# The residual sum of a convolution block, with its keep flag, on POOL instead of DVE

### What is the reference?

```python
def _prune(x, thresh):
    amax = jnp.max(jnp.abs(x), axis=(2, 3), keepdims=True)
    return jnp.where(amax < thresh, jnp.zeros_like(x), x)
...
h = jax.nn.relu(_bn(h, bn2_g, bn2_b, bn2_m, bn2_v))
h = _prune(h, PW_THRESH)
...
x = x + _L0_conv_ref(_ln_c(x), ...)
t = _to_tokens(x)
t = t + _L0_ffn_ref(_ln_t(t), ...)     # router, top 1024 tokens of each expert, two products with GELU, scatter-add
x = _from_tokens(t, x)
```

### What does the change do?

The flag, the product with the flag and the sum leave DVE's stream. POOL makes the flag, multiplies `act2` in place by it, and adds `x_res` into `x1`, with the same waits as before and one more semaphore between product and sum. POOL does this between its setup and its first gather.

```diff
+        s_kpt = sem("act2_kept")
...
+            def step(pair, u):
+                on3, img3, q3, use3 = image(pair, u, 3)
+                if on3:
+                    pool.wait_ge(s_sg2, img3 + 1)
+                    pool.sem_inc(s_pool, 1)
+                    nc.gpsimd.tensor_scalar(keep2[:, 1:2], keep2[:, 0:1], 0.5 - HW, None, ALU.is_gt).then_inc(s_kp2, 1)
+                    pool.wait_ge(s_kp2, img3 + 1)
+                    pool.sem_inc(s_pool, 1)
+                    nc.gpsimd.tensor_scalar(act2[:, q3, :], act2[:, q3, :], keep2[:, 1:2], None, ALU.mult).then_inc(s_kpt, 1)
+                    pool.wait_ge(s_kpt, img3 + 1)
+                    pool.wait_ge(s_xres[q3], use3 * 16 + 16)
+                    if since(img3, 2):
+                        pool.wait_ge(s_t3, img3 * 2 - 2)
+                        pool.wait_ge(s_x1c[q3], use3 * 16)
+                    pool.sem_inc(s_pool, 1)
+                    nc.gpsimd.tensor_tensor(x1[:, q3, :], act2[:, q3, :], x_res[:, q3, :], ALU.add).then_inc(s_x1, 1)
+
+            steps(pool, step)
...
-                if on3:
-
-                    dve.wait_ge(s_sg2, img3 + 1)
-                    nc.vector.tensor_scalar(keep2[:, 1:2], keep2[:, 0:1], 0.5 - HW, None, ALU.is_gt).then_inc(s_kp2, 1)
-                    dve.wait_ge(s_kp2, img3 + 1)
-                    dve.wait_ge(s_xres[q3], use3 * 16 + 16)
-                    if since(img3, 2):
-                        dve.wait_ge(s_t3, img3 * 2 - 2)
-                        dve.wait_ge(s_x1c[q3], use3 * 16)
-                    nc.vector.scalar_tensor_tensor(x1[:, q3, :], act2[:, q3, :], keep2[:, 1:2], x_res[:, q3, :],
-                                                   ALU.mult, ALU.add).then_inc(s_x1, 1)
```

### What did one profiled run look like?

One profiled execution on the slowest core, in us unless ns is written; L12 is line 12 of the kernel. 1 busy time (PEld: TensorE's weight loads), 2 busy tenths in 40 slices (PEclk: granted clock), 3 DMA queues, 4 the chain that ended last, 5 costly groups with the idle time before them and its releaser, 6 DMA issues. The chain is left out here.

```text
span 533.8 us, 6516 instructions
## 1 busy us (share of the span) xinstructions
PE 369.8 (69%) x1532; PEld 225.0 (42%) x1532; DVE 320.2 (60%) x1059; ACT 271.6 (51%) x581; POOL 167.4 (31%) x153
## 2 busy tenths in 40 slices
PE   2989998999999976300026598895969596940575
PEld 1755665666566555200023344443434243410454
DVE  4578999999999886688865245463335220120354
ACT  3357888989889957766501336353334333400000
POOL 3000000000000000000017268787878888668000
PEclk9989999999999986555556799997979697995555
DMA  3413665454466333500002034452525343334898
GB/s 98 127 55 128 202 199 175 152 174 162 156 190 202 123 123 109 158 2 0 0 5 56 22 83 35 91 74 48 79 46 79 46 83 42 31 30 34 223 396 349
DMA packets 33957, 58.56 MB, mean 110 GB/s; under 512 B 5864, under 2 KB 18320, under 8 KB 33936
## 3 DMA queue, kind: packets, MB, share of 16 engines
q1 hardware_dynamic: 20016, 43.15, 25.4%
q0 software_dynamic: 11264, 8.66, 12.7%
q10 hardware_dynamic: 2656, 6.51, 3.2%
HBM read 28.02 MB, written 23.86 MB: 97 GB/s over the span
## 5 line engine op out<-in xcount | busy, mean ns | idle before, releaser
L377 POOL DMA_INDIRECT picked<-token_rows,gather_idx x64 | 61.9, 967 | 301.7 <-issue 289.9
L391 POOL DMA_INDIRECT moe_sum<-y_rows,scatter_idx x64 | 100.2, 1566 | 24.0 <-issue 23.4
L626 PE MATMUL psC<-x_pad,tap_diag 128*128 128x392 f32 x256 | 92.5, 505 | 8.8 <-ACT x_pad L522 8.8
L909 DVE SCALAR_TENSOR_TENSOR conv<-x_pad,taps_w,conv 128x784 f32<-128x784 f32 x64 | 66.1, 1032 | 0.2
L796 PE MATMUL psC<-hid,w 128*128 128x512 f32 x128 | 64.6, 662 | 1.3 <-issue 1.2
L626 PEld LDWEIGHTS psC<-x_pad,tap_diag 128*128 128x128 f32 x256 | 46.8, 192 | 40.1 <-ACT x_pad L522 7.9
L1190 DVE TENSOR_SCALAR y_T<-psC,b_T 128x256 f32<-128x256 f32 x32 | 14.0, 479 | 72.2 <-PE psC L796 72.1
L575 ACT ACTIVATE hid<-psB,b_T 128x512 f32<-128x512 f32 x32 | 22.0, 687 | 57.2 <-PE psB L787 35.7
L499 ACT ACTIVATE ln_tok<-psA,ln_sm 112x128 f32<-112x128 f32 x112 | 40.5, 459 | 2.7 <-DVE ln_sm L901 2.7
L796 PEld LDWEIGHTS psC<-hid,w 128*128 128x128 f32 x128 | 27.0, 217 | 33.7 <-issue 33.7
L787 PE MATMUL psB<-picked_T,w 128*128 128x512 f32 x64 | 35.6, 668 | 6.9 <-issue 6.8
(11 more groups left out here) (203 smaller groups left out, 655.0 us busy)
## 6 DMA issues: line engine op xcount, KB each, us to landing
token_rows<-rows SPq DMA_DIRECT2D x16, 416.5 KB, 3.0
x_in<-in_x_dram SPq DMA_DIRECT2D x16, 392.0 KB, 3.8
x_res<-in_x_dram SPq DMA_DIRECT2D x16, 392.0 KB, 4.5
moe_sum<-zero_rows SPq DMA_DIRECT2D x16, 392.0 KB, 5.0
x_all<-x SPq DMA_DIRECT2D x16, 392.0 KB, 2.9
out_dram<-act ACTq DMA_DIRECT2D x16, 392.0 KB, 5.8
w<-in_L_ffn_W_dram SPq DMA_DIRECT2D x16, 256.0 KB
ln_tok<-moe_sum SPq DMA_DIRECT2D x8, 392.0 KB, 5.7
```

The lines of the kernel that those rows point to most:

```text
L377: nc.gpsimd.indirect_dma_start(out=picked[:, q, b, :], out_offset=None, in_=rows_dram, in_offset=bass.IndirectOffsetOnAxis(ap=gather_idx[: ...
L391: nc.gpsimd.indirect_dma_start(out=y_dram, out_offset=bass.IndirectOffsetOnAxis(ap=scatter_idx[:, q, b:b + 1], axis=0), in_=y_rows[:, q, b ...
L626: ins = nc.tensor.matmul(psC[:, h, 0:HALF].rearrange("c (h w) -> c h w", w=W), tap_diag[:, n, :], x_pad_v[:, q, y0:y0 + LINES, dx:dx + W], ...
L909: return nc.vector.scalar_tensor_tensor(o, x_pad_v[:, q, y0 + dy:y0 + dy + lines, dx:dx + W], taps_w[:, PE_TAPS + n:PE_TAPS + n + 1], acc, ...
```

### How fast was the old version?

| | |
|---|---|
| time, median of 3 runs | 534.54 us (528.55 to 536.61) |
| time of the profiled execution | 535.84 us |
| its span | 533.8 us |
| PE busy | 369.8 us (69%) |
| DVE busy | 320.2 us (60%) |
| ACT busy | 271.6 us (51%) |
| POOL busy | 167.4 us (31%) |

### What happened to the run time?

The edit cost 5.4% of the run time.

The change makes the kernel slower: 562.26 us, the median of 10 runs (556.77 to 565.52), against 536.64 us before in 10 runs (528.55 to 538.04). The ratio is 1.054, with a 95% interval of 1.045 to 1.062; it is taken over the runs in the faster of two states that executions of one kernel show, and the medians of all runs give 1.048. The fastest run after the change is 18.7 us above the slowest before it. The forecast was 539 us, in a range of 527 to 546.

The account below looks back on a forecast made before the run. The pipeline over the images was taken as bound by a nearly full DVE, with short ACT and PE waits. Against 6 us of gain stood 7.5 us of loss, held somewhat likelier (0.55); it predicted 539 us, range 527 to 546.

Parts of the forecast that it names:

- a loss of 0.5 us an image: Pipeline over the images: DVE takes the second convolution half at about 135.7 instead of 135.21, 7.5 us over 15 images; chance 0.55.
- a gain of 0.4 us: Pipeline over the images: the engines don't hinder each other, 0.4 us kept an image, time about 529 us; chance 0.45.
- its two sums: Over 15 images: 7.5 us lost if DVE stands until POOL is done, or at best 6 us won if not.
- What bounds the stage: Pipeline over the 16 images: DVE nearly full, ACT and PE wait under 1 us an image, PE 0.85 us before the convolution.
- That the two engines get in each other's way: After DVE's row statistics: small operations with two SBUF inputs stand until POOL's sum is done, at about 135.2; chance 0.55.
- the size of the product: POOL's product with the flag, one input, 784 elements: put at 0.8 us, where a fill takes 0.73 at the least.
- That the sum is not urgent: The sum moved to POOL can come later, since PE turns it into rows only one step later.
- The gain: Taking 1.36 us off DVE keeps at best about 0.4 us an image, as DVE then needs PE's second convolution half.

### Why was the prediction wrong?

The forecast was 539 us: a loss of 0.5 us an image if the two engines hinder each other, a gain of 0.4 us if they don't. The figure itself is neither of its two sums. From the 534.5 us of the three runs then at hand, 7.5 us of loss give 542 and 6 us of gain 528.5; weighted with their chances, 0.55 and 0.45, they give about 536. The measured loss is about 26 us, 536.64 to 562.26, far outside all of them.

The main cause: POOL's sum, which reads two tiles of SBUF for 1.84 us, holds up a DVE operation that reads two SBUF inputs until it is done. That operation is the square (or the addition behind it) of the row moments. It takes 0.16 us before and 1.65 us after (median), it ends within 0.03 us of POOL's sum, and ACT's square root, the padded copy of the next image and PE's convolution wait behind it. With nothing changed but those two DVE operations, put ahead of the second convolution half so that they are over when POOL's sum starts, the kernel took 537.23 us instead of 562.26; the same reorder in the kernel before, without the move to POOL, is worth about 2 us (535.56 against 537.82). With flag and sum left on DVE and POOL doing the same work on tiles of its own, it took 566.55 us.

Point by point:

- **What bounds the stage**, the pipeline over the images, was right: DVE nearly full, PE and ACT with short pauses, and the chain from the row moments through ACT's root and the padded copy into the convolution. PE's pauses ahead of it went from 8.8 to 22.1 us, 13.3 of the 19.8 us lost between the first and the last flag.
- **That the two engines get in each other's way** was right for POOL's sum, and was given the larger chance (0.55). The held operation was not the one foreseen: the forecast had the first row moments held, ahead of the second convolution half, and the square behind that half was. The Trainium skill, "SBUF — State Buffer", section "Who interferes with whom", says that a VectorE instruction with two SBUF inputs contends with a GpSimd instruction that reads SBUF, and that the second to issue stands until the first is done. For POOL's sum the trace agrees: 0.16 us becomes 1.63 us, with both ends at 132.46 to 132.48.
- **The step that failed is the size of the product.** The prediction put POOL's product, with one input, at 0.8 us, from a fill of 896 elements in 0.834 us. It takes 2.26 us, longer than the sum (1.84 us, estimated at 1.7). A fill reads nothing, and so it was no bound from above for an operation that reads a tile and a scalar of each partition. By the forecast the sum ended 3.1 us behind the flag's start, 0.5 us behind the end of the second convolution half, for which DVE had to wait anyway; it ends 4.9 us behind it, with the held moment behind the convolution half instead of ahead of it. Worked out again with the measured sizes: the sum's end at 132.08 + 4.92 = 137.00 in the image that the prediction used, 0.17 us for the addition, and the root at 137.2 instead of 136.14, 1.1 us an image or 16 us in 15.
- That the hold alone does not cost the time, and that it matters where it falls, the kernel without POOL's product shows: it took 534.45 us. DVE is held there for 1.25 us (median), but PE ends the second half just then, so nobody misses the time. A product of the 0.8 us that the forecast gave it was not run.
- **That the sum is not urgent** was right for 15 images and wrong for the last, which the sum of terms left out. Behind it nothing else is in work: PE waits 2.98 us for POOL, and from the last flag to the search it is 13.21 us instead of 9.73. These 3.5 us stay in the run with the two DVE operations put ahead as well (13.22).
- **The clock** was not in the sum of terms either. Over the pipeline PE was granted 0.95 of its full clock before (40 to 218 us) and 0.90 after (40 to 241 us). After a pause of 2.03 us the eight matmuls of one convolution half took 4.59 us instead of 2.9, with 0.67 granted from 119.0 to 124.2 us, a mix of the two levels of 1.2 and 2.4 GHz. Whether the longer pauses are what lowered the clock was not tested apart. In all, the matmuls of the convolution took 4.9 us longer (97.4 against 92.5), and the 16 and 3.5 us above with these come to 24.4 us, where the spans differ by 23.5. How much of the 4.9 us lies on the path was not separated.
- **The gain**, that moving 1.36 us an image off DVE would win at most 0.4 us, held as an upper bound: with the hold out of the way the move wins 1.3 us in 15 images, 0.1 us each, and pays 3.5 at the end.

### What carries over to other kernels?

Before work goes to POOL, lay its operations, with the time POOL needs for that very kind of operation, over the other engine's timeline, and look which small operations of DVE with two SBUF inputs start inside a two-input operation of POOL: the smallest of them costs as much as what is left of POOL's. A hold is free where DVE would wait anyway, and in front of a chain it costs most of its length (here some 1.5 us of hold and 1.32 us of loss an image, PE's lower clock included). Here a change of the order on DVE was all that was needed. An operation that is off the critical path in the steady state is on it for the last item of a pipeline.

### What did the runs show of the hardware?

- POOL's product with one tile and a scalar of each partition, 128 x 784 in float32, took 2.26 us in all 16 images (2256 to 2261 ns); the sum of two tiles took 1.84 us. One input was not cheaper than two. For the sum, the Trainium skill, "GPSIMD Engine Reference", section 3.1, gives 4497 ns for 2048 elements, so by estimate 1.72 us for 784; the trace has 1.84.
- POOL's product held DVE only in its first part. In three images the first row moment, with two SBUF inputs, started 0.32 to 0.35 us into the product; it took 0.59 to 0.61 us and ended 0.93 to 0.94 us into it. Moments that started 0.8 us into it or later took 0.16 to 0.17 us, as without it:

```profile
140.77 2.26 POOL L405 TENSOR_SCALAR act<-act,keep 128x784 f32<-128x784 f32 x1 [0.20 <-POOL keep L402]
141.59 0.17 DVE L899 TENSOR_TENSOR row_sm<-row_st 112x7 f32<-112x7 f32 x1
141.68 0.17 DVE L900 TENSOR_TENSOR row_sm<-row_st 112x7 f32<-112x7 f32 x1
141.76 0.16 DVE L901 TENSOR_TENSOR row_sm<-row_st 112x7 f32<-112x7 f32 x1
```

  Here the page "SBUF — State Buffer" of the Trainium skill, section "Who interferes with whom", and the measurement differ: its rule would have these three, with two SBUF inputs each, stand until the product is done, 1.3 us later. The measurement decides, for the product of this kernel.
- The hold goes the other way too. With flag and sum kept on DVE and the same work beside them on POOL, DVE's sum of 784 elements, with two SBUF inputs, took 1.03 to 1.04 us in all 16 images, as without POOL's work. POOL's product, which started during it, took 2.72 to 2.95 us instead of 2.26. Its end stood 2.12 to 2.14 us behind the end of DVE's sum in all 16 images, however early it had started. So what lengthened it was DVE's sum, and not a slower rate on its other tiles.
